# Keys and context pieces of layers 2 and 3 made inside layer 1's cross-attention, one block for the expert layer, and self-attention in interleaved steps of single banks

### What is the reference?

```python
x = x + L0_xattn(ln(x), ctx)   # causal self-attention, 16 heads of 8, and cross-attention with the context
x = x + L0_ffn(ln(x))          # int4 weights and a low-rank term
x = x + L1_xattn(ln(x), ctx)   # self-attention, then cross-attention, 16 heads of 32, each with a gelu MLP
x = x + L1_ffn(ln(x))          # ternary weights, relu
x = x + L2_xattn(ln(x), ctx)   # cross-attention, one head of width 64
x = x + L2_ffn(ln(x))          # below
x = x + L3_xattn(ln(x), ctx)   # cross-attention, 16 heads of 8
x = x + L3_ffn(ln(x))          # weights and activations rounded to fp4 in blocks of 16

def L2_ffn(fx):
    shared_out = swiglu(fx @ w_shared_in) @ w_shared_out
    probs = softmax(fx @ w_gate + gate_bias)         # 8 experts
    top_val, top_idx = top_k(probs, 2)
    wdense = zeros.at[rows, top_idx].add(top_val)
    hid = swiglu(fx @ w1_shared)
    return shared_out + sum(wdense[:, e:e+1] * (hid @ w2[e]) for e in range(8))
```

### What does the change do?

- Self-attention: drains go bank by bank over 7 banks. A step holds the score products of one pair of heads and the maximum products of another pair, three pairs ahead, in turn; "weigh" is split into values and ones, and ScalarE copies both sums out before VectorE divides.
- Narrow cross-attention: each step brings one maximum, two steps ahead instead of one; the cut of the maxima and the turn of the outputs come one step earlier.
- Wide cross-attention: its plan also projects, cuts and sends layer 3's keys, cuts the context pieces for layer 2, and loads the values and small weights of layers 2 and 3, which live in a store for the whole program.
- Layer 2: the attention reads those tiles. The expert part is one block; ranks come from comparing all pairs of experts in one operation each for greater and equal.

```diff
--- before.py
+++ after.py
...
-    fills = [("qproj",), ("kproj",), ("vproj",), ("max", 0, 0), ("max", 0, 1), ("max", 1, 0), ("max", 1, 1), ("neg", 0),
-             ("max", 2, 0), ("scores", 0, 0), ("neg", 1), ("max", 2, 1), ("scores", 0, 1), ("max", 3, 0), ("scores", 1, 0),
-             ("neg", 2), ("max", 3, 1), ("scores", 1, 1), ("scores", 2, 0), ("neg", 3), ("scores", 2, 1), ("scores", 3, 0),
-             ("scores", 3, 1), ("out",)]
...
+    lead = 3
+    plan = [("bank", "qproj", 0), ("bank", "kproj", 0), ("bank", "qproj", 1),
+            ("step", (), (("max", 0, 0), ("max", 0, 1))), ("row", 0), ("bank", "kproj", 1),
+            ("step", (), (("max", 1, 0),)), ("cut", 0), ("bank", "vproj", 0), ("row", 1), ("bank", "neg", 0)]
+    for g in range(2 * GT):
+        n, h = g // 2, g % 2
+        ahead = [("max", (g + lead) // 2, (g + lead) % 2)] if g + lead < 2 * GT else []
+        plan.append(("step", (("scores", n, h),), tuple(ahead)))
+        if ahead and ahead[0][2] == 1:
+            plan.append(("cut", ahead[0][1]))
+        if g == 0:
+            plan.append(("bank", "vproj", 1))
+        if h == 1 and n + 1 < GT:
+            plan.append(("bank", "neg", n + 1))
+        if h == 1 and n:
+            plan += [("weigh", n - 1, "values")]
+        if h == 0 and n >= 2:
+            plan += [("weigh", n - 2, "ones"), ("take", n - 2)]
+    plan += [("weigh", GT - 2, "ones"), ("take", GT - 2), ("weigh", GT - 1, "values"), ("weigh", GT - 1, "ones"),
+             ("take", GT - 1), ("out", 0), ("out", 1)]
...
-        pr, pm = sb("probs", [P, 2, HG, 2 * S]), sb("probs_kept", [P, 2, HG, QT, P])
-        ot, rden = sb("ot", [P, GT, S]), sb("rden", [P, S])
+        pr, pm = sb("probs", [P, 3, HG, 2 * S]), sb("probs_kept", [P, 3, HG, QT, P])
+        oc, ot, rden = sb("oc", [P, 2 * S]), sb("ot", [P, GT, S]), sb("rden", [P, S])
...
+        def bank(of):
+            return k.ps[:, banks[of] % 7, :]
...
+                    for t in range(QT):
+                        for of in parts:
+                            for i in range(2):
+                                ins = product(of, i, t)
+                    for of in step[1]:
                         for t in range(QT):
                             for i in range(2):
...
+                                ins = shift(of, i, t)
...
+                elif kind == "weigh" and step[2] == "ones":
+                    n = step[1]
+                    p = pr[:, n % 3, :, :]
+                    for t in range(QT):
+                        for j in range(HG):
+                            ins = pe.matmul(lbank[rows(j), seen[t][0]:seen[t][1]], ones_f[:], p[:, j, at_t[t][0]:at_t[t][1]],
+                                            start=False, stop=(t == QT - 1))
+                    ins.then_inc(pv_done, 1)
...
+                elif kind == "take":
+                    n = step[1]
+                    act.wait_ge(pv_done, n + 1)
+                    if n:
+                        act.wait_ge(weighted, n)
...
+                    dve.wait_ge(taken, n + 1)
+                    dve.reciprocal(rden[:], oc[:, S:2 * S]).then_inc(rden_ready, 1)
                     dve.wait_ge(rden_ready, n + 1)
-                    dve.tensor_tensor(ot[:, n, :], obank(n), rden[:], ALU.mult).then_inc(weighted, 1)
+                    dve.tensor_tensor(ot[:, n, :], oc[:, 0:S], rden[:], ALU.mult).then_inc(weighted, 1)
...
-            sp.dma_start(ctx_r[0:CC, :], ctx_t[0]).then_inc(ctx_in, 16)
-            sp.dma_start(v[:, 0:KT - 1, 0:CC], ctx_tokens[0][0:LCP - P, :].rearrange("(t p) c -> p t c", p=P)).then_inc(v_in, 16)
-            sp.dma_start(v[0:LC - LCP + P, KT - 1, 0:CC], ctx_tokens[0][LCP - P:LC, :]).then_inc(v_in, 16)
             weights.fetch(sp)
-            keys.fetch(sp)
...
-            dve.wait_ge(ctx_in, 16)
-            dve.tensor_copy(c12[0:CC, :], ctx_r[0:CC, :]).then_inc(parts, 1)
-            dve.wait_ge(parts, 1)
-            dve.tensor_tensor(c12[CC:P, :], ctx_r[0:CC, :], c12[0:CC, :], ALU.subtract).then_inc(parts, 1)
...
-            keys.set_pads(dve)
...
-            for i, (rows, value) in enumerate(((qc[CC:P, :], 0.0), (ctx_r[CC:P, :], 0.0), (v[:, :, CC:R], 1.0),
-                                               (ctx_r[CC:R, :], 1.0), (wv[0:CC, C:C + 1], 0.0), (wv[CC:R, 0:C], 0.0),
-                                               (wv[CC:R, C:C + 1], 1.0))):
-                pool.memset(rows, value).then_inc(set_up, 1)
-                pool.wait_ge(set_up, i + 1)
             weights.clear(pool)
-            keys.set_ones(pool)
+            pool.memset(qc[CC:P, :], 0.0).then_inc(set_up, 1)
+            pool.wait_ge(set_up, 1)
...
-    plan += [("cut", 0), ("pair", "max", 1, 0), ("bank", "neg", 0)]
+    plan += [("cut", 0), ("pair", "max", 1, 0), ("bank", "neg", 0), ("pair", "max", 1, 1)]
     for p in range(PAIRS):
         for T in range(KSTEPS):
-            maxes = [("max", g, i) for g, i in ([(p + 1, T + 1)], [(p + 1, 5), (p + 1, 6)], [], [(p + 2, 0)])[
-                     0 if T < 4 else T - 3] if g < PAIRS]
+            g, i = (p + 1, T + 2) if T + 2 < KSTEPS else (p + 2, T + 2 - KSTEPS)
+            maxes = [("max", g, i)] if g < PAIRS else []
             if T == KSTEPS - 1 and p + 1 < PAIRS:
                 plan.append(("bank", "neg", p + 1))
             plan.append(("scores", p, T, tuple(maxes)))
-            if T == KSTEPS - 2 and p + 1 < PAIRS:
+            if T == KSTEPS - 3 and p + 1 < PAIRS:
                 plan.append(("cut", p + 1))
...
-            if T == KSTEPS - 2 and p:
+            if T == KSTEPS - 3 and p:
                 plan.append(("pair", "turn", p - 1))
...
+    for c, (p, T) in enumerate(((1, 3), (1, 5), (3, 1), (3, 3))):
+        extra[p, T] += [("keyproj", c)]
+    extra[3, 5] += [("second",)]
...
+        @block.sync
+        def _(sp):
+            sp.dma_start(store.wk3[:], store.wk3_dram).then_inc(keys.ctx_in, 16)
+            sp.dma_start(store.v[:, 0:KT - 1, 0:CC], store.tokens[0:LCP - P, :].rearrange("(t p) c -> p t c", p=P)).then_inc(loaded, 16)
+            sp.dma_start(store.v[0:LC - LCP + P, KT - 1, 0:CC], store.tokens[LCP - P:LC, :]).then_inc(loaded, 16)
+            sp.wait_ge(rowed, 5)
+            sp.dma_start(store.wv[0:CC, 0:C], store.wv_dram).then_inc(loaded, 16)
+            for dst, src in store.small:
+                sp.dma_start(dst, src).then_inc(loaded, 16)
+            keys.send_pieces(sp)
+            sp.wait_ge(loaded, 16 * (3 + len(store.small)))
...
+                    elif kind == "keyproj":
+                        lo, hi = CHUNKS[of[1]]
+                        if of[1] == 0:
+                            pe.wait_ge(rowed, 2)
+                            pe.wait_ge(keys.ctx_in, 16)
+                        ins = pe.matmul(bank(of)[:, 0:hi - lo], store.wk3[0:R, :], ctx_s[0:R, lo:hi], start=True, stop=True)
...
+                    elif kind == "keyproj":
+                        lo, hi = CHUNKS[of[1]]
+                        act.activation(tiles.kp[0][:, lo:hi], bank(of)[:, 0:hi - lo], ACT.Copy).then_inc(keys.drained, 1)
+                        act.activation(tiles.kf[:, lo:hi], bank(of)[:, 0:hi - lo], ACT.Copy).then_inc(bank_free, 1)
...
+                elif kind == "second":
+                    keys.cut_second(act)
...
+                    if step[1] == PAIRS - 1 and step[2] == 1:
+                        dve.tensor_copy(store.c12[0:CC, :], ctx_s[0:CC, :]).then_inc(pieces, 1)
+                    elif step[1] == PAIRS - 1 and step[2] == 3:
+                        dve.wait_ge(pieces, 1)
+                        dve.tensor_tensor(store.c12[CC:P, :], ctx_s[0:CC, :], store.c12[0:CC, :], ALU.subtract)
...
+                    if p == 1:
+                        pool.wait_ge(cut, 2 * p + 2)
+                        for i, (rows_of, value) in enumerate(((ctx_s[CC:P, :], 0.0), (ctx_s[CC:R, :], 1.0),
+                                                              (store.wv[0:CC, C:C + 1], 0.0), (store.wv[CC:R, 0:C], 0.0),
+                                                              (store.wv[CC:R, C:C + 1], 1.0), (store.v[:, :, CC:R], 1.0))):
+                            pool.memset(rows_of, value).then_inc(rowed, 1)
+                            pool.wait_ge(rowed, i + 1)
+                    elif p == 4:
+                        wait_bank_free(pool, ("keyproj", 3))
+                        keys.cut_first(pool)
+                    elif p == 5:
+                        keys.cut_third(pool)
...
+class Store:
...
+        self.wk3_dram, self.tokens = a["l3_wk_t"], a["ctx_512"][0]
...
+        self.small = [(self.wq[:], a["L2_xattn_Wq"]), (self.bq[:], vec_col(a["L2_xattn_bq"])), (self.wk[:], a["l2_wk_t"]),
+                      (self.bv[:], spread(a["L2_xattn_bv"])),
+                      (self.wg[:], a["L2_ffn_w_gate"]), (self.bg[:], vec_row(a["L2_ffn_gate_bias"])),
+                      (self.wi[:], a["L2_ffn_w_shared_in"]), (self.w1[:], a["L2_ffn_w1_shared"]),
```

(168 more changed lines are left out.)

473 lines of the change are left out of this document (184 added, 289 removed).

### Where does the old version spend its time?

The page is one execution under the profiler, slowest core; times in us unless marked ns, Lnnn a source line. Parts: engine busy times, 40 slices in busy tenths (PEclk is TensorE's granted clock), DMA queues, the critical chain, the costliest instruction groups (busy, mean ns, idle before and its releaser), DMA issues. The chain is left out here.

```text
span 650.9 us, 11780 instructions; the slowest of 8 cores (640.5 to 650.9 us)
## 1 busy us (share of the span) xinstructions
PE 525.8 (81%) x4738; PEld 265.2 (41%) x4738; DVE 335.0 (51%) x604; ACT 290.6 (45%) x597; POOL 94.0 (14%) x191
## 2 busy tenths in 40 slices
PE   4499789997699779999899999876881767899855
PEld 2366423332366553454444555462441431233222
DVE  2355678881343554444444442233727247888445
ACT  3223278885122235544444434331231224888831
POOL 2510000000413550000000000115013030000012
PEclk9999689998775989999999989986585675999965
DMA  5690000000350100000000000004126410000000
GB/s 115 82 174 3 2 1 1 2 2 1 96 169 1 26 1 2 1 1 3 1 2 1 3 1 1 2 0 86 41 53 126 88 26 1 1 2 2 1 1 9
DMA packets 22165, 18.36 MB, mean 28 GB/s; under 512 B 7886, under 2 KB 18286, under 8 KB 22110
## 3 DMA queue, kind: packets, MB, share of 16 engines
q1 hardware_dynamic: 22014, 17.40, 12.5%
q0 software_dynamic: 96, 0.20, 0.1%
HBM read 10.12 MB, written 0.13 MB: 16 GB/s over the span
## 5 line engine op out<-in xcount | busy, mean ns | idle before, releaser
L1487 DVE TENSOR_REDUCE mx<-ps 128x2 f32<-128x1024 f32 x96 | 114.0, 1223 | 24.2 <-PE ps L1368 23.0
L1472 ACT ACTIVATE probs<-ps 128x512 f32<-128x512 f32 (+1 forms) x224 | 114.9, 566 | 19.4 <-PE ps L1411 15.8
L1797 DVE TENSOR_REDUCE mx<-ps 128x2 f32<-128x802 f32 x64 | 62.3, 991 | 78.6 <-PE ps L1648 78.6
L1783 ACT ACTIVATE probs<-ps 128x512 f32<-128x512 f32 (+1 forms) x112 | 57.3, 563 | 69.1 <-PE ps L1717 69.1
L1430 PE MATMUL ps<-probs,v 128*9 128x256 f32 (+1 forms) x832 | 71.4, 393 | 3.8 <-ACT oc L1479 2.6
L1696 PE MATMUL ps<-qf,kf 32*128 32x256 f32 (+1 forms) x416 | 60.3, 404 | 9.1 <-ACT probs L1783 6.2
L1648 PE MATMUL ps<-kf,qf 32*128 32x401 f32 x256 | 57.3, 542 | 0.0
L1411 PE MATMUL ps<-qs,kt 64*128 64x256 bf16 (+1 forms) x416 | 44.2, 286 | 7.9 <-ACT probs L1472 5.7
L1696 PEld LDWEIGHTS ps<-qf,kf 32*128 32x128 f32 (+1 forms) x416 | 34.9, 182 | 36.3 <-ACT probs L1783 23.2
L1368 PE MATMUL ps<-kt,qs 64*128 64x512 bf16 x192 | 40.9, 423 | 7.0 <-DVE mx L1487 4.3
L111 PE MATMUL ps<-steady,identb 128*128 128x512 bf16 x92 | 29.3, 459 | 10.3 <-PEq L2302 4.6
(11 more groups left out here) (381 smaller groups left out, 804.1 us busy)
## 6 DMA issues: line engine op xcount, KB each, us to landing
kt<-k SPq DMA_DIRECT2D x12, 400.2 KB, 8.2
kt<-ones_rows SPq DMA_DIRECT2D x4, 400.2 KB, 5.2
li<-in_L_xattn_a_li_w SPq DMA_DIRECT2D x5, 256.0 KB, 3.6
ctx_s<-in_ctx_t SPq DMA_DIRECT2D x2, 400.2 KB, 5.1
qs<-q_pieces SPq DMA_DIRECT2D x9, 64.0 KB, 9.2
wq<-in_l_wq SPq DMA_DIRECT2D x2, 256.0 KB, 4.0
wk<-in_l_wk SPq DMA_DIRECT2D x2, 256.0 KB, 4.5
wv<-in_l_wv SPq DMA_DIRECT2D x2, 256.0 KB, 4.9
```

The costliest lines, as they stand in the source:

```text
L1472: act.activation(pr[0:m, s % RINGS, i, 0:wide], bank(of)[0:m, 0:wide], ACT.Exp, scale=scale).then_inc(bank_free, 1)
L1487: dve.tensor_reduce(mx[:, h, 4 * (T // 3) + T % 3, :], two(of), AX_X, ALU.max).then_inc(pair_free, 1)
L1783: act.activation(pr[0:m, s % RINGS, i, 0:wide], bank(of)[0:m, 0:wide], ACT.Exp, scale=scale).then_inc(bank_free, 1)
L1797: dve.tensor_reduce(mx[:, p % 2, i, :], two(of)[:, :, 0:CH], AX_X, ALU.max).then_inc(pair_free, 1)
```

### How long did it take before?

| stage | window | TensorE | VectorE | ScalarE | granted clock |
|---|---|---|---|---|---|
| layer 0, self-attention | 26 to 66 | 36.70 | 18.13 | 10.84 | 1.00 |
| layer 0, narrow cross-attention | 66 to 152 | 76.11 | 64.21 | 62.99 | 0.90 |
| layer 1, self-attention | 176 to 224 | 43.41 | 19.90 | 11.34 | 0.72 |
| layer 1, wide cross-attention | 243 to 396 | 144.15 | 71.47 | 72.49 | 0.99 |
| layer 2, norm and attention | 440 to 481 | 31.62 | 20.91 | 7.71 | 0.71 |
| layer 2, experts | 481 to 524 | 20.33 | 17.49 | 11.16 | 0.60 |
| layer 3, narrow cross-attention | 524 to 618 | 79.06 | 66.16 | 67.01 | 0.89 |

### What was predicted before the run?

The prediction took TensorE to bound the attention stages and hand-overs layer 2. From 656 us: layer 2 -28, keys +5, self-attention -13.5, narrow cross-attention -5, giving 614 us, range 599 to 630.

### Faster or slower?

The kernel now needs 5.1% less time.

After the change the kernel takes 621.55 us (median of 4 runs, 619.33 to 623.85); beside it the kernel before took 655.35 us. The ratio is 0.949, with a 95% interval of 0.943 to 0.955. The forecast was 614 us, range 599 to 630: the time lies inside the range, 8 us above its centre. The profiled execution took 620.54 us, and the span of its slowest core, core 4, is 618.8 us. Executions in which a die ran some per cent longer at a lower granted clock are left out of the times and ratios here.

The account below looks back on a forecast made before the run.

Parts of the forecast that it names:

- The expert part was to fall from 42 to 17.5 us: Layer 2, second norm to last add: 42 us becomes about 17.5, as hidden product skips the ranks, now six operations.
- Layer 2's attention was to gain 3.5 us from an earlier first product: Layer 2's attention: with context pieces, values and weights resident, the maxima start about 3 to 5 us earlier.
- The keys inside the wide cross-attention were to cost 5 us: Layer 1's wide cross-attention: layer 3's keys add products and a ScalarE wait for the GpSimd cut of 3.21 us; charged 5.
- the 2 to 4 us of the forecast: Wide cross-attention: products that the keys add where TensorE is nearly always busy, 2 to 4 us.
- The self-attention was to gain 13.5 us from four row groups: Self-attention: maxima and scores on four row groups gain 4.5 us in layer 0 and 9 in layer 1.
- this price: Self-attention products: eight records take 0.92 us with two row groups, sixteen take 0.83 with four.
- The narrow cross-attention was to gain 5 us: Narrow cross-attention: earlier maximum closes the bubble at the pair's turn, 0.5 over 14 periods, less 1.2 twice for lead.
- The strongest way to be slower: Wide cross-attention key pieces stall ScalarE and VectorE every pair, smaller drains cost self-attention its gain: about 665 us; slower 0.02.

### Why was the forecast near, and which of its terms were off?

The kernel went from 655.35 to 621.55 us (ratio 0.949, interval 0.943 to 0.955) where 614 was forecast. The main cause of the gain is layer 2: it got 37.3 us shorter (stage medians with the norm that follows), and its expert part alone went from 42.46 to 15.92 us. With the row of blocks put back in that part, and all the rest of the change kept, the kernel took 638.32 us and the part 32.87. The main loss is one wait inside the wide cross-attention, which cost 9.7 us. That the total came within 8 us of the forecast is in part luck: the terms for the keys and for the self-attention were each 8.4 us too favourable by stage lengths, and layer 2 gave 9.3 us more than was counted on.

- **The expert part was to fall from 42 to 17.5 us: right, it fell to 15.92.** The reasons hold too. 9.6 us came from taking the key projection, its GpSimd cut and the loads out of the part (42.46 to 32.87 us), 15.1 from having one block (32.87 to 17.81, both with the ranks by the loop over eight experts), and 1.9 from comparing all pairs of experts at once (17.81 to 15.92). In the row of blocks TensorE waits 8.28 us for the block of ranks before it starts the gated products; in one block these need no ranks. The ranks are a small piece, as the loop runs beside products that are needed anyway. Two things I had not counted: the expert products ran at the higher clock level, 3.65 us instead of 6.13, and the router's small VectorE operations no longer ran beside the GpSimd cut, which had stretched two of them to 3.09 and 3.13 us where 0.17 to 0.18 is usual. The Trainium skill, "SBUF — State Buffer", section "SBUF: two separate sides", says that a VectorE operation with two inputs in SBUF and a GpSimd operation that reads SBUF lock each other out of a shared port pair. This case agrees: the same subtraction of 128x16 numbers took 3.09 us beside a cut of 3.21 us, and 0.18 us where the cut was gone.

- **Layer 2's attention was to gain 3.5 us from an earlier first product: it gained 9.9.** The term was mis-sized. The first product over the context pieces comes 6.5 us earlier (13.36 us after the stage's start before, 6.86 after), since it waits for neither load, cast nor a block of loads. The 16 maximum products then follow each other at 0.275 us instead of 0.447, which is 2.8 us more: before, they ran at the lower clock level, in a stage where TensorE had waited for the loads. The clock over norm and attention rose from 0.70 to 0.94. The forecast took the start as only 3 to 5 us earlier and did not count the clock; that the shorter wait is what raised the clock is read from the traces and not isolated by a run.

- **The keys inside the wide cross-attention were to cost 5 us: they cost 13.4.** This is the step that failed. I had charged the products and a ScalarE wait of 3.2 us, and nothing for what the wait does to TensorE. The wait was real (3.42 us for the GpSimd cut), it stood ahead of the probabilities that TensorE needed, and TensorE idled 3.81 us. Behind it the granted clock was 0.50 from about 341 to 354 us, and the same 228 records took 25.21 us instead of 19.28: 3.8 us of idle time and 5.9 of slower products make the 9.7 by which this pair's period grew (21.25 to 30.99 us). With nothing but the waiting step moved to the next pair, the period was 21.25 us again at a clock of 1.00, the stage took 179.24 us instead of 189.83, and the kernel 605.99 and 608.45 in two executions (ratio 0.927, interval 0.921 to 0.933). The GpSimd cut and the sends of the first key piece lay in the same pair in that run, and the sends of the second piece ran behind it at a clock of 1.00, so none of them is the cause. What stays, 2.8 us (176.40 to 179.24), is the price of all the work that was added to the stage; the 2 to 4 us of the forecast were right for that.

- **The self-attention was to gain 13.5 us from four row groups: the rebuild is worth about 5.8.** This step failed as well. With plan and heads of before put back, the two stages took 40.66 and 44.91 us instead of 39.66 and 40.16. That the products get shorter was right: 16 records of scores and maxima take 0.76 us from their start to the next product (41.21 to 41.97 us), where eight of maxima took 0.85 and eight of scores 0.76 by the same measure. The forecast had this price from a row of another kind, the product with ones, which uses all 128 rows and 32 columns, so that its size fits is luck. But a step still comes every 2.0 to 2.8 us (41.21, 43.97, 45.95, 48.72), which is 2.5 on average and hardly less than before (2.59), since TensorE then waits 1.01 us for VectorE's maxima or 0.34 for ScalarE's probabilities to free the banks (a drain is such an operation, which empties a PSUM bank). I had read the price from TensorE's row and had not asked what the drains could follow. On core 3 TensorE is busy 30.2 us instead of 34.2 from 30 to 66 us, in layer 0, and most of that came back as waiting; the forecast had put the drains at nothing. The end of the stage explains at most a small part: with two copies of the sums the stages took 0.7 and 0.3 us less, which the scatter between runs covers. That the drains set the step is read from the trace, not isolated: a run with another order of the products in its text left them overlapped as they were. How much of the missing 8 us goes to the drains stays open. Layer 1 gains most of the 5.8, and there the granted clock rose from between 0.74 and 0.81 on the eight cores (180 to 224 us) to between 0.88 and 0.97 (180 to 214 us).

- **The narrow cross-attention was to gain 5 us: right, 5.3.** A period fell from 9.37 to 8.98 us in the window of one pair of heads in layer 3, 0.4 where 0.5 was forecast. VectorE is busy 7.96 us as before (7.97), and its idle time in a period fell from 1.40 to 1.02, which is the whole change; no run puts this part back alone:

```profile
549.92:558.90 8.98, 8.43 (x104) 3.03 (x103) 7.96 (x10) 7.95 (x18) 0.39 (x3) 1.00 0.01 2
```

- **The strongest way to be slower was that the key pieces stall ScalarE and VectorE in every pair, to 665 us.** It happened in one pair of heads only; that one cost 9.7 us, and moving one step took it away. The other half of that warning, that smaller drains cost the self-attention its gain, came true in part: some 5.8 of 13.5 us were left.

### What carries over to other kernels?

Work put into a stage where TensorE is always busy has two prices, its products and the longest wait that it puts ahead of TensorE's next input; the second can also cost the clock, here 5.9 us for an idle time of 3.8. Put such a wait where its producer has long finished, which moves no work and gave back 10.6 us of the stage here. When a row of small blocks becomes one, look for what was waiting only because of a block's end, and price a shorter product only after reading what the drains behind it can follow.

### What did the runs show of the hardware that was not expected?

The clock's fall came from a short pause in a stage that is otherwise nearly fully busy: TensorE had been busy 19.14 us of 19.93 at 1.00, idled 3.81, and was granted 0.50 from 342 to 353 us, although it was busy 10.21 us of these 11. With the waiting step in another place, and no such pause, the same period ran at 1.00 throughout.

TensorE's records of products on other row groups do not start in the order of the kernel's text: with four score products written ahead of the maximum products, the records start by turns at 182.11, 182.14, 182.43 and 182.46 us. The Trainium skill, "TensorE: Matmul & The Clock Gate", section "The mechanism", says that matmuls start and end in strict program order; in these records the starts do not follow the order of the kernel's text. No run shows the order in which TensorE was handed the products, so whether the engine or a step ahead of it changed the order stays open. As ends of matmuls are modelled in a profile, the starts are what this rests on.
